# Attention inside a hybrid layer: the next pair's projections laid over all 64 steps, value tiles halved, a half head's first values one step later

## The edit

The Q and K projections are issued in units of one matmul of 512 columns, 64 units over the steps 0 to 39 of a pair (before: two in each of the steps 0 to 31). V tiles are cut into halves of four matmuls each, 32 half tiles over the steps 40 to 63 (before: a whole tile in each of the steps 32 to 47). Samples are at the steps 41, 42, 45 and 48, all in bank `psp[1]`, and the second group of V tiles waits for them. At step 2 of a half head (but the very first) no values are computed; step 3 computes them for two steps. The values of a pair's first half head wait for the eviction of the V group that they read. For the first pair the samples stand between its first V half tiles.

```diff
+        QK_STEPS, SAMPLE_STEPS = 40, (41, 42, 45, 48)
+        def late(s):
+            return s % 16 == 2 and s > 2
+        def ahead(rates, total):
+            done = [min(sum(rates[:j]), total) for j in range(65)]
+            return done[:64] + [total]
+        QK_DONE = ahead([{2: 3, 3: 0}.get(j % 16, 1 + (j * 11 % 19 < 12)) for j in range(QK_STEPS - 1)] + [64], 64)
+        V_DONE = ahead([0] * QK_STEPS + [1] * 8 + [0, 1] + [3, 0] + [1 + (j % 3 < 2) for j in range(12)], 32)
...
-                                t.wait_ge(*sem["negc"].at(p))
...
-                def v_tile(p, tt):
-                    if tt == 0:
+                def v_half(p, u):
+                    tt, c0 = u // 2, u % 2 * 4
+                    if u == 0:
                         t.wait_ge(*wld(p, 2).dma(p // 2 + 1))
...
+                    if u == 0:
+                        t.wait_ge(*sem["qke"].at(8 * p + 7))
+                    elif u == 8:
+                        t.wait_ge(*sem["negc"].at(p + 1))
+                    elif u % 8 == 0:
+                        t.wait_ge(*sem["vev"].at(4 * p + u // 8 - 1))
+                    for c in range(c0, c0 + 4):
...
                 def sample(p, r):
-                    if r == 0:
-                        t.wait_ge(*sem["vev"].at(4 * p + 4))
-                        t.matmul(psp[0][:, 0:128], KAB[p % 2][0:64, 0:T:16], QAB[p % 2][0:64, 0:T:16],
-                                 start=True, stop=True)
-                        t.matmul(psp[1][:, 0:128], KAB[p % 2][64:128, 0:T:16], QAB[p % 2][64:128, 0:T:16],
-                                 start=True, stop=True).then_inc(sem["smp"].h)
+                    if r < 2:
+                        rows = slice(r * 64, (r + 1) * 64)
+                        if r == 0:
+                            t.wait_ge(*sem["qke"].at(8 * p + 8))
+                        else:
+                            t.wait_ge(*sem["smp"].at(4 * p + 1))
+                        m = t.matmul(psp[1][:, r * 128:(r + 1) * 128], KAB[p % 2][rows, 0:T:16],
+                                     QAB[p % 2][rows, 0:T:16], start=True, stop=True)
...
                 def values(s):
...
+                    if s % 64 < 16 and kb % 4 == 0:
+                        t.wait_ge(*sem["vev"].at(4 * (s // 64) + kb // 4 + 1))
...
-                for tt in range(NTT):
-                    v_tile(0, tt)
-                for r in range(3):
-                    sample(0, r)
+                for u in range(32):
+                    if u in (1, 2, 4, 6):
+                        sample(0, (1, 2, 4, 6).index(u))
+                    v_half(0, u)
...
                     scores(s)
-                    if s >= 2:
+                    if s >= 2 and not late(s):
+                        if late(s - 1):
+                            values(s - 3)
                         values(s - 2)
                     if p < NCH - 1:
-                        if j < 32:
-                            qk_part(p + 1, j // 16, j // 4 % 4, j % 4 * 2, j % 4 * 2 + 2)
-                        elif j < 48:
-                            v_tile(p + 1, j - 32)
-                        elif j in (50, 54, 58):
-                            sample(p + 1, (j - 50) // 4)
+                        for u in range(QK_DONE[j], QK_DONE[j + 1]):
+                            qk_part(p + 1, u // 32, u // 8 % 4, u % 8, u % 8 + 1)
+                        if j in SAMPLE_STEPS:
+                            sample(p + 1, SAMPLE_STEPS.index(j))
+                        for u in range(V_DONE[j], V_DONE[j + 1]):
+                            v_half(p + 1, u)
```

More of the change, by code:

```diff
@@ L1254, in v_tile @@
                         m = t.matmul(psp[tt // 4 % 2][:, (tt % 4) * 128:(tt % 4 + 1) * 128], fm(c, tt * 128, 128),
                                      wslice(p, 2, c), start=(c == 0), stop=(c == NCH - 1))
-                    if tt % 4 == 3:
+                    if u % 8 == 7:
                         m.then_inc(sem["vp"].h)
                 def sample(p, r):
-                    if r == 0:
-                        t.wait_ge(*sem["vev"].at(4 * p + 4))
-                        t.matmul(psp[0][:, 0:128], KAB[p % 2][0:64, 0:T:16], QAB[p % 2][0:64, 0:T:16],
-                                 start=True, stop=True)
-                        t.matmul(psp[1][:, 0:128], KAB[p % 2][64:128, 0:T:16], QAB[p % 2][64:128, 0:T:16],
-                                 start=True, stop=True).then_inc(sem["smp"].h)
-                    elif r == 1:
+                    if r < 2:
[6 more added lines that the diff above has]
+                                     QAB[p % 2][rows, 0:T:16], start=True, stop=True)
+                    elif r == 2:
@@ L1267, in sample @@
                         t.wait_ge(*sem["mx"].at(2 * p + 1))
-                        t.transpose(psp[0][0:2, 128:256], SM[:, SM_MISC:SM_MISC + 2], IDF[:, :]).then_inc(sem["smp"].h)
+                        m = t.transpose(psp[1][0:2, 256:384], SM[:, SM_MISC:SM_MISC + 2], IDF[:, :])
                     else:
                         t.wait_ge(*sem["mx"].at(2 * p + 2))
-                        t.matmul(psp[1][:, 128:130], ONEF[0:2, 0:128], SM[0:2, SM_MISC + 3:SM_MISC + 5],
-                                 start=True, stop=True).then_inc(sem["smp"].h)
+                        m = t.matmul(psp[1][:, 384:386], ONEF[0:2, 0:128], SM[0:2, SM_MISC + 3:SM_MISC + 5],
+                                     start=True, stop=True)
@@ L1274, in values @@
+                    m.then_inc(sem["smp"].h)
                 def values(s):
@@ L1358, in sample_max @@
                 def sample_max(p, r):
[L1359 to L1365, removed]
+                    v.wait_ge(*sem["smp"].at(4 * p + r + 1))
+                    if r == 1:
+                        v.reduce_max(out=SM[:, SM_MISC:SM_MISC + 2], in_=psp[1][:, 0:256].rearrange("p (r n) -> p r n", r=2),
+                                     axis=AX.X).then_inc(sem["mx"].h)
+                    elif r == 2:
+                        v.reduce_max(out=SM[0:2, SM_MISC + 2:SM_MISC + 3], in_=psp[1][0:2, 256:384], axis=AX.X)
                         v.drain()
@@ L1369, in sample_max @@
                                         op1=ALU.bypass).then_inc(sem["mx"].h)
-                    else:
-                        v.tensor_scalar(out=CNEGC[:, (p % 2) * 2:(p % 2) * 2 + 2], in0=psp[1][:, 128:130],
+                    elif r == 3:
+                        v.tensor_scalar(out=CNEGC[:, (p % 2) * 2:(p % 2) * 2 + 2], in0=psp[1][:, 384:386],
                                         scalar1=-0.125, scalar2=-CSLACK, op0=ALU.mult, op1=ALU.add
@@ L1396, in _ @@
                 m.then_inc(sem["ones"].h)
+                for r in range(4):
+                    sample_max(0, r)
                 for g in range(4):
                     v_out(0, g)
-                for r in range(3):
-                    sample_max(0, r)
                 for s in range(NST):
@@ L1405, in _ @@
                     if p < NCH - 1:
[L1406 to L1411, removed]
+                        for u in range(QK_DONE[j], QK_DONE[j + 1]):
+                            if u % 8 == 7:
+                                qk_out(p + 1, u // 32, u // 8 % 4)
+                        if j in SAMPLE_STEPS:
+                            sample_max(p + 1, SAMPLE_STEPS.index(j))
+                        for u in range(V_DONE[j], V_DONE[j + 1]):
+                            if u % 8 == 7:
+                                v_out(p + 1, u // 8)
                 normalise(31)
         stL.close()
-        close(wa=64, wb=64, wc=64, wd=64, we=64, wf=64, qk=64, qke=64, vp=32, vev=32, ones=1, smp=24, mx=16, negc=8, swp=512,
+        close(wa=64, wb=64, wc=64, wd=64, we=64, wf=64, qk=64, qke=64, vp=32, vev=32, ones=1, smp=32, mx=16, negc=8, swp=512,
               sc_s=512, exp=512, pv=512, pvn=32)
```

## What the kernel has to compute

```python
def _layer(x, sinu, ...):
    xl = _ln(x, ln1_g, ln1_b)
    q = (xl @ wq + bq).reshape(b_, s_, NH, DPH)      # NH = 16 heads, DPH = 64
    k = (xl @ wk + bk).reshape(b_, s_, NH, DPH)
    v = (xl @ wv + bv).reshape(b_, s_, NH, DPH)
    qk = _apply_rotary(jnp.concatenate([q, k], axis=-2), sinu)
    q, k = jnp.split(qk, 2, axis=-2)
    q = q / math.sqrt(DPH)
    probs = jax.nn.softmax(jnp.einsum('bqhd,bkhd->bhqk', q, k), axis=-1)
    att = jnp.einsum('bhqk,bkhd->bqhd', probs, v).reshape(b_, s_, h_)
    x = x + att @ wo
    ...                                              # layernorm, MLP
```

## The kernel as it stood

| what | value |
|---|---|
| median of 3 runs | 3129.14 us (3124.19 to 3132.12) |
| profiled execution, its own time | 3129.22 us |
| its span, slowest core | 3127.6 us (cores 3114.0 to 3127.6) |
| TensorE busy | 2687.5 us (86%) |
| ScalarE busy | 1762.2 us (56%) |
| VectorE busy | 850.4 us (27%) |
| exponentials (L1337), 1024 of them | 1097.6 us |
| attention steps of the first layer | 681.3 to about 1247 us |

### Its profile

The page is one execution under the profiler, slowest core; times in us unless marked ns, Lnnn a source line. Parts: engine busy times, 40 slices in busy tenths (PEclk is TensorE's granted clock), DMA queues, the critical chain, the costliest instruction groups (busy, mean ns, idle before and its releaser), DMA issues. The chain is left out here.

```text
span 3127.6 us, 59745 instructions; the slowest of 8 cores (3114.0 to 3127.6 us)
## 1 busy us (share of the span) xinstructions
PE 2687.5 (86%) x24176; PEld 1422.2 (45%) x24176; DVE 850.4 (27%) x1783; ACT 1762.2 (56%) x1916; POOL 229.6 (7%) x175
## 2 busy tenths in 40 slices
PE   0799877489999997899999959999997889999957
PEld 0467543254444444444444444444444444444423
DVE  3333357832121210310100251122221230100248
ACT  4311236659999999542032049999999653023034
POOL 1100003110000000001001010000000000100113
PEclk9999978789999999999999979999999999999979
DMA  9900102231111110145746632111101035756742
GB/s 211 68 2 2 26 4 81 82 52 22 22 29 22 22 22 18 13 70 68 80 69 76 60 42 28 22 22 25 22 15 32 1 68 78 71 69 80 101 116 107
DMA packets 268460, 157.74 MB, mean 50 GB/s; under 512 B 212512, under 2 KB 249632, under 8 KB 268064
## 3 DMA queue, kind: packets, MB, share of 16 engines
q0 software_dynamic: 242864, 92.28, 26.9%
q1 hardware_dynamic: 25328, 61.63, 6.5%
HBM read 214.71 MB, written 18.88 MB: 75 GB/s over the span
## 5 line engine op out<-in xcount | busy, mean ns | idle before, releaser
L1337 ACT ACTIVATE XTMPF<-cpsS_l,cNEGC 128x1024 bf16<-128x1024 f32 x1024 | 1097.6, 1129 | 33.6 <-PE cpsS_l L1298 31.2
L1282 PE MATMUL cpsV_l<-cVB_l,XTMPF 128*128 128x65 bf16 x8192 | 428.6, 195 | 39.9 <-DVE BIG L1382 38.1
L1480 PE MATMUL dpsH_l<-XNFM,WBUF 128*128 128x512 bf16 x2048 | 442.7, 379 | 3.5 <-PEq L1075 3.5
L1282 PEld LDWEIGHTS cpsV_l<-cVB_l,XTMPF 128*128 128x128 bf16 x8192 | 306.5, 98 | 278.5 <-issue 278.5
L1240 PE MATMUL cpsp_l<-XNFM,WBUF 128*128 128x512 bf16 x1024 | 301.5, 387 | 15.6 <-DMA WBUF<-bwq 15.5
L1480 PEld LDWEIGHTS dpsH_l<-XNFM,WBUF 128*128 128x128 bf16 x2048 | 200.2, 98 | 244.7 <-issue 4.0
L1507 ACT ACTIVATE BIG<-dpsH_l,cB1C 128x512 bf16<-128x512 f32 x128 | 87.8, 687 | 367.5 <-PE dpsH_l L1480 367.4
L1540 DVE COPY SOFT<-dpsH_l 128x512 f32<-128x512 f32 x64 | 44.3, 692 | 824.6 <-PE dpsH_l L1493 819.3
L1297 PE MATMUL cpsS_l<-cQBA_l,cKBA_l 64*128 64x512 bf16 x512 | 195.5, 382 | 55.4 <-ACT XTMPF L1337 55.3
L1493 PE MATMUL dpsH_l<-BIG,WBUF 128*128 128x512 bf16 x1024 | 231.4, 379 | 4.1 <-ACT cHID_l L1507 4.1
L1493 PE MATMUL dpsH_l<-cHID_l,WBUF 128*128 128x512 bf16 x1024 | 231.5, 379 | 0.0
(11 more groups left out here) (267 smaller groups left out, 2949.0 us busy)
## 6 DMA issues: line engine op xcount, KB each, us to landing
WBUF<-bw POOLq DMA_DIRECT2D x64, 1024.0 KB, 9.7
X<-x SPq DMA_DIRECT2D x4, 2048.0 KB, 19.5
spill<-X SPq DMA_DIRECT2D x16, 512.0 KB, 2.6
cKBA_l<-cKAB_l SPq DMA_DIRECT2D x32, 256.0 KB, 3.5
XTMPF<-spill SPq DMA_DIRECT2D x16, 512.0 KB, 4.4
y<-X SPq DMA_DIRECT2D x16, 512.0 KB, 2.6
XNFM<-fw SPq DMA_DIRECT2D x4, 1024.0 KB, 16.8
BIG<-wqkv POOLq DMA_DIRECT2D x16, 256.0 KB, 27.4
```

Of the source, the lines that this page charges most:

```text
L1282: m = t.matmul(psV[i // 4][:, (i % 4) * 65:(i % 4 + 1) * 65], ut(s)[:, i * 128:(i + 1) * 128], VB[h // 2 % 2][:, (h % 2) * 1040 + kb * 65: ...
L1337: sc.activation(out=ut(s), in_=psS[s % 2][:, :], func=AF.Exp, bias=CNEGC[:, c:c + 1], scale=0.125).then_inc(sem["exp"].h)
L1480: m = t.matmul(psH[k % 4][:, :], WBUF[:, o:o + 128], fm(c, half * 1024 + tg * 512, 512), start=(c == 0), stop=(c == NCH - 1))
```

## Timing with the edit

The kernel now takes 3043.6 us (median of 10 runs; before in the same comparisons 3131.3). The forecast was 3040 (3026 to 3064).

A forecast was written before the change was run, and what follows sets the result against it. TensorE was taken to bound query and key steps, ScalarE value steps, making a pair 65.3 us against 71.3. Savings of 84 us in pairs, 2 in last pairs and 3 at starts, together 89, turn 3129 into 3040 (3026 to 3064).

The forecast's parts named there:

- TensorE was the limit in steps with projections (1.105 us), ScalarE (1.01 us) in the others: Attention stage before the change: 48 of a pair's 64 steps at 1.105 us by TensorE, 16 at about 1.01 by ScalarE.
- The query and key units take 40.8 us over 40 steps: Query and key steps of a pair: 40 x 0.67 us for scores and values plus 64 x 0.218 for units, 40.8 us.
- The 24 value steps are limited by ScalarE and take 24.2 us: Steps with V half tiles: TensorE needs 23.1 us, so ScalarE's 24 x 1.01 = 24.2 us limits there.
- The late values take away most of the gaps: Half heads' beginnings: 1.5 to 1.7 us of other work over a 1.3 us normalisation removes most gaps of 0.57 to 0.62.
- The two parts add up: Pairs with projections: spreading and late values together give about 65.3 us against 71.3; seven pairs in two layers save 84 us.
- The last pairs lose their gaps, about 2 us in all: Each layer's last pair, without projections: its gaps at half heads' beginnings vanish, saving about 2 us in all.
- Start of a layer, 1.5 us saved in each: Samples within the first values: of 2.8 us from first sample matmul to first scores, perhaps 1.5 saved per layer, so 3.
- The clock holds: Attention stage: TensorE nearly always busy, yet no fall of the granted clock expected from 1.00.
- ScalarE's 1.01 us holds beside the projections, and the samples and evictions among the value tiles don't stop TensorE: Attention pairs: ScalarE keeps its 1.01 us step during projections, and the sample chain and evictions cause no 6 us TensorE stop.
- the strongest ways to be no faster: Attention pairs: ScalarE's step slows or TensorE stops about 6 us per pair, giving about 3125; within 0.3% 0.03, slower 0.01.

## Afterwards

### Why the prediction was right

The forecast was 3040 us, the kernel takes 3043.6, 2.7% less than before. The main cause is that TensorE's projections, which ran in 48 of the 64 steps of a pair and made TensorE the limit there, were laid over all 64, where TensorE's work nearly equals ScalarE's, together with the late values (a half head's first values computed one step later), which keep the filled engine from standing still. A pair of heads took 71.26 us before, 69.0 with the late values alone, 68.9 with the spreading alone, and 65.65 with both; fourteen times 5.61 is 78.5 of the 85 us.

- **TensorE was the limit in steps with projections (1.105 us), ScalarE (1.01 us) in the others.** Right. With ScalarE's work halved, steps with projections stayed at 1.10 us and those without fell to 0.67.
- **The query and key units take 40.8 us over 40 steps.** Right: 40.72.
- **The 24 value steps are limited by ScalarE and take 24.2 us.** This step failed: they took 24.95 us, and TensorE was the limit in part of them. The forecast had averaged the 32 half tiles of V (four matmuls each) over all 24 steps, 23.1 us of TensorE's work, but the schedule puts 20 of them into the last twelve steps, which took 12.53 us with TensorE busy throughout, against 12.1 for ScalarE. The first twelve, with 12 half tiles and the samples, took 12.42: the two matmuls that sample scores for the exponential's bias, which the 23.1 left out, lengthen their steps from 0.89 to 1.37 us, as each has a place of its own among value tiles. (Before, both ran side by side in one step where no projections stood, and the next steps, 0.67 us each for TensorE, made up for it.) Only 0.3 us stood for all unevenness, so a pair was forecast at 65.3 and measured 65.65; 14 x 0.35 is 5 us. With the samples read from contiguous columns the step took 1.16 us, the first twelve steps 12.01, the last twelve still 12.53, and the pair 65.3. The Trainium skill, SBUF — State Buffer, "Door 1: The DMA port swizzle", says that full bandwidth needs consecutive accesses in the same 16-byte line. The samples step 32 bytes from one bf16 element to the next; the trace agrees in direction, 0.43 us for the matmul strided and 0.23 contiguous.
- **The late values take away most of the gaps.** Right. Alone they saved 30 us (31 was expected of them), by closing gaps of 0.57 to 0.62 us, and 137 exponentials then followed each other without one. In the changed kernel TensorE waits nowhere in the pair shown.
- **The two parts add up.** The forecast summed them in the final schedule, which was right, but they don't add when taken alone: spreading alone saved 39 us, late values alone 30, both 85. In the spread schedule TensorE has nothing left with which to regain a stall. Four stalls of 0.58 to 0.80 us for the normalisation, and 0.58 us of waiting for ScalarE after them, are the whole 3.3 us by which a pair with the spreading alone is longer. My expectation for spreading alone, 3077, counted four stalls of 0.6 us and no wait behind them, and missed the measured 3089.8.
- **The last pairs lose their gaps, about 2 us in all.** Too much. Before the change the last pair of the first layer showed one gap, of 0.40 us, and then none in 61 exponentials: without projections TensorE catches up at 0.67 us a step and ScalarE doesn't notice the stall. The 61 exponentials behind that gap took 62.03 us before and about 62.3 after.
- **Start of a layer, 1.5 us saved in each.** Too much: from the first V matmul to the first exponential 13.11 us became 12.04 in the first layer and 12.66 became 12.03 in the second, so 1.07 and 0.63 saved. TensorE still waits 0.78 us for the eviction of the last keys before the first sample, and 0.39 us for the chain of maxima.
- **The clock holds.** Right for the pairs with projections: 1.00 where TensorE was busy 65.52 of 65.60 us. In the last pair it fell to 0.81 and 0.76 for some 8 us, as it had before the change. At a layer's start it had read 0.50 for 4 us and now reads 1.00; that the first exponentials come closer together there, by about 0.7 us in the first layer and 1.8 in the second, stood in no term of the forecast.
- **ScalarE's 1.01 us holds beside the projections, and the samples and evictions among the value tiles don't stop TensorE.** Both were named as the strongest ways to be no faster, and neither came. With spreading alone 16 exponentials next to projections took 16.19 us, as without them. The two sample matmuls cost TensorE 0.95 us in a pair, where stops of 6 us were feared, and its timeline shows no wait there. The Trainium skill, ScalarE: Activation LUTs, "What ACT_TABLE_LOAD costs", gives about 280 ns + 0.833 ns per element for an activation with a pointer bias, and an overlap of about 93 ns between consecutive ones, which makes an estimate of 1.04 us for 1024 elements. The measured 1.01 is somewhat less, and the measurement decides.

Part of the closeness is luck. The pairs, the layers' starts and the last pairs each fell short, together by about 9 us; the gain at the first exponentials, which was not forecast, gave back some 2.5. That leaves about 83 us where 85 were measured; the remaining 2 to 3 us were not traced and lie within the interval of the measurement.

### What to carry to other kernels

Where two engines each limit a part of a loop, compare the sums of their work over the whole period, not their busy shares: 65 us of TensorE and 64 to 65 of ScalarE had taken 69 because they were full at different times, and 2.2 more in gaps. Moving work so that both are full at once is worth the difference, but it also uses up the slack that had hidden or limited stalls, so the stalls must be closed in the same change. An average over a stretch is a bound only if the work is laid evenly over it: 32 half tiles fit in 24 steps, 20 in the last twelve did not. A long record of an engine isn't proof that it is the limit; the pitch of its instructions where nothing else holds it (16.19 for 16 against 17.67) is.

### What the runs showed of the hardware

A matmul of 64 rows by 128 columns, strided by 32 bytes, with a full-height half tile after it, costs TensorE 0.48 us in its place; contiguous 0.27; and strided with nothing but the next scores behind it 0.26 (0.93 us from values to values against 0.67, in the kernel with V in whole tiles). How much of this is the change between matmuls of 64 and of 128 rows no run here isolates.

The granted clock fell in the last pair, where the projections end and TensorE's busy share goes from all to about three quarters. Stretches of the kernel after:

```profile
1130.00:1138.00 8.00, 8.00 (x130) 5.38 (x126) 0.88 (x3) 8.00 (x9) 0.00 (x0) 1.00 0.02 4
...
1150.00:1154.00 4.00, 2.95 (x43) 1.67 (x43) 0.00 (x0) 4.00 (x5) 0.00 (x0) 1.00 1.06 155
1154.00:1158.00 4.00, 2.86 (x39) 1.75 (x38) 1.00 (x4) 4.00 (x5) 0.00 (x0) 0.81 0.49 91
1158.00:1162.00 4.00, 3.66 (x45) 1.88 (x42) 0.00 (x0) 3.62 (x5) 0.00 (x0) 0.76 0.00 0
```

The values between the two levels (0.5 is 1.2 GHz, 1.00 is 2.4) are means over a stretch. The kernel before shows the same dip in its last pair (0.88 and 0.70 between 1180 and 1188 us). ScalarE's gap of 0.38 us at 1158.5 us falls into it; that the dip is its cause is not shown.
